# Layer-norm sums of the last block taken by TensorE straight from the data, in two PSUM banks of their own

**Profiler page.** How to read it: one execution, slowest core, us unless ns; L and a number is a source line. 1 busy time by engine, 2 the same in 40 slices (tenths; PEclk the granted TensorE clock), 3 DMA queues, 4 the chain that set the end, 5 groups by cost and what they waited for, 6 DMA issues and landing times.

```text
span 1108.4 us, 19285 instructions; the slowest of 8 cores (1098.3 to 1108.4 us)
## 1 busy us (share of the span) xinstructions
PE 991.0 (89%) x6374; PEld 650.3 (59%) x6374; DVE 613.4 (55%) x951; ACT 422.9 (38%) x781; POOL 102.8 (9%) x209
## 2 busy tenths in 40 slices
PE   7478829999999999997989899999999999899960
PEld 4245515666666666664656565666666666566640
DVE  0779791211113453244778879324555557888888
ACT  2669773334411111110234586721111112564440
POOL 2460001000000000200013000000000000000000
PEclk9789968999999999998999899999999999999995
DMA  9862218999966886798289731698979751300114
GB/s 220 210 154 68 61 39 163 200 235 228 226 147 131 163 166 145 170 186 256 74 196 170 179 93 53 141 199 221 204 174 209 149 122 23 131 1 2 54 75 178
DMA packets 54385, 161.19 MB, mean 145 GB/s; under 512 B 6032, under 2 KB 17424, under 8 KB 54288
## 3 DMA queue, kind: packets, MB, share of 16 engines
q0 software_dynamic: 17280, 62.92, 32.9%
q1 hardware_dynamic: 32976, 77.31, 24.3%
q10 hardware_dynamic: 4032, 19.73, 5.1%
HBM read 197.56 MB, written 21.10 MB: 197 GB/s over the span
## 4 chain that ended last, share of the span: by engine, by line
PE 63%; DVE 12%; DMA 11%; issue 8%; ACT 5%; DVEq 1%; ACTq 1%; POOL 0%; SPq 0%; POOLq 0%
PE ps L588 59%; DMA ffst<-wt_ffn 5%; DMA wsl<-wt_o 4%; DVE M L908 3%; ACT aT L659 2%; DMA xa<-xB 2%; DVE X L883 2%; PE ps L531 1%; DVE Xh L1016 1%; PE ps L526 1%; ACT aT L728 1%; DVE x4b L883 1%; DVE x4a L883 1%; DVE xa L883 1%; DVE S L960 1%
## 5 line engine op out<-in xcount | busy, mean ns | idle before, releaser
L588 PE MATMUL ps<-M,wsl 128*128 128x342 bf16 (+1 forms) x2304 | 341.1, 310 | 23.4 <-DVE M L908 22.5
L588 PEld LDWEIGHTS ps<-M,wsl 128*128 128x128 bf16 x2304 | 226.2, 98 | 138.1 <-issue 28.9
L588 PE MATMUL ps<-mb,wsl 128*128 128x342 bf16 (+2 forms) x1536 | 231.8, 314 | 13.6 <-ACT Xh L693 7.6
L588 PE MATMUL ps<-Xh,wsl 128*128 128x342 bf16 (+1 forms) x1536 | 222.9, 308 | 0.0
L588 PEld LDWEIGHTS ps<-mb,wsl 128*128 128x128 bf16 x1536 | 151.1, 99 | 94.8 <-issue 16.9
L588 PEld LDWEIGHTS ps<-Xh,wsl 128*128 128x128 bf16 x1536 | 149.4, 97 | 73.4 <-issue 0.2
L919 DVE TENSOR_TENSOR tmp<-ps,s_t 128x342 f32<-128x342 f32 (+1 forms) x48 | 24.6, 512 | 221.2 <-PE ps L588 178.4
L588 PE MATMUL ps<-Xh,w 128*128 128x342 bf16 (+1 forms) x768 | 112.1, 308 | 0.0
L588 PEld LDWEIGHTS ps<-Xh,w 128*128 128x128 fp8e4 x768 | 75.3, 98 | 37.3 <-issue 1.2
L659 ACT ACTIVATE aT<-xa,vec,c1mug 128x342 f32<-128x342 f32 (+1 forms) x144 | 84.9, 662 | 30.7 <-DVE M L908 19.1
L1036 DVE TENSOR_TENSOR tmp<-ps,r_t 128x342 f32<-128x342 f32 (+1 forms) x48 | 24.5, 511 | 100.6 <-PE ps L588 100.6
(11 more groups left out here) (96 smaller groups left out, 804.4 us busy)
## 6 DMA issues: line engine op xcount, KB each, us to landing
ffst<-wt_ffn SPq DMA_DIRECT2D x56, 512.0 KB, 10.8
sx<-xB SPq DMA_DIRECT2D x24, 344.0 KB, 8.2
xa<-xB SPq DMA_DIRECT2D x24, 344.0 KB, 3.5
x1s<-X ACTq DMA_DIRECT2D x12, 688.0 KB, 13.8
xp<-x1s SPq DMA_DIRECT2D x48, 172.0 KB, 5.6
wsl<-wt_r POOLq DMA_DIRECT2D x16, 512.0 KB, 10.8
wsl<-wt_k POOLq DMA_DIRECT2D x16, 512.0 KB, 10.5
wsl<-wt_v POOLq DMA_DIRECT2D x16, 512.0 KB, 10.9
```

Source lines behind the costliest of these rows:

```text
L588: mm = e.matmul(bank(key)[:, lo:W], lhs[:, k, :], rhs, start=(k == 0), stop=(k == CH - 1))
```

**Timings so far.**

| what | value |
|---|---|
| time, 3 runs | 1109.03, 1190.77, 1227.61 us |
| the profiled execution: time, span | 1109.95 us, 1108.4 us |
| granted clock, span of its eight cores | 0.946 to 0.953, 1098.3 to 1108.4 us |
| busy: TensorE, VectorE, ScalarE | 991.0, 613.4, 422.9 us (89%, 55%, 38%) |
| chain that ended last | PE 63%, DVE 12%, DMA 11%, issue 8%, ACT 5% |
| 1018.00 to 1034.00 us: TensorE, VectorE, ScalarE busy | 16.00, 9.60, 13.63 us |
| 1034.00 to 1055.00 us | 21.00, 20.58, 5.85 us |
| 1071.00 to 1090.40 us | 2.62, 18.64, 2.81 us |
| 1090.40 to 1108.40 us | 0.00, 13.01, 0.98 us |

**Task.**

```python
# x: (4, 2048, 2048) float32; every weight is 2048 x 2048
def attn(x):                       # RWKV-like time mix, then channel mix
    h = layernorm(x, ln1_g, ln1_b); hp = shift(h)
    r = sigmoid(mix(h, hp, mu_r) @ Wr.T); k = mix(h, hp, mu_k) @ Wk.T; v = mix(h, hp, mu_v) @ Wv.T
    ek = exp(u + k)
    x = x + (r * (ek * v / (ek + 1e-8))) @ Wout.T
    h2 = layernorm(x, ln2_g, ln2_b); h2p = shift(h2)
    r2 = sigmoid(mix(h2, h2p, cmu_r) @ cWr.T)
    k2 = square(relu(mix(h2, h2p, cmu_k) @ cWk.T))
    return x + r2 * (k2 @ cWv.T)

def ffn(x):                        # weights rounded to -1, 0, 1 times one scale
    scale = mean(abs(weight))
    w = clip(round(weight / (scale + 1e-10)), -1, 1) * scale
    return x @ w.T + bias

x = layernorm(x + attn(x))
out = layernorm(x + ffn(x))        # the change acts on the statistics of this layernorm
```

**Modification.** In the last block (n = 11) VectorE folds nothing more. TensorE takes each pair of slices from `x4` and each pair of squares from `sqt` with four float32 matmuls by `ones`, accumulated over eight pairs in banks 4 and 5 (`last_sums`). The groups of pairs 0 to 4 stand behind units 7, 9, 11, 13 and 15 of the last block, those of pairs 5 to 7 at the end. The f8 units now take four banks in turn instead of six, and a unit waits for what held its bank last. In the other two blocks the fold of a pair stands two slices later in VectorE's program, with the last two folds at the block's end.

```diff
@@ -69,6 +69,17 @@
 EV = eviction_counts()
 
 
+def bank_plan():
+    banks, prev, holder = [], [], {}
+    for i, key in enumerate(ORDER):
+        j = (i - U[("f8", 0, 0)]) % 4 if key[0] == "f8" else i % 6
+        banks.append(j)
+        prev.append(holder.get(j))
+        holder[j] = key
+    return banks, prev
+
+
+BANK, BEFORE = bank_plan()
 MPOS = {"r": 0, "v": 1, "k": 2}
 
 
@@ -122,7 +133,7 @@
 
 SQUARES = square_order()
 SQI = {pair: i for i, pair in enumerate(SQUARES)}
-FOLD = {pair: i for i, pair in enumerate(pair for pair in SQUARES if pair[1])}
+FOLD = {pair: i for i, pair in enumerate(pair for pair in SQUARES if pair[1] and pair[0] < 11)}
 S_SET = {3: 0, 4: 0, 5: 0, 6: 0, 7: 1, 8: 2, 9: 0, 10: 0, 11: 0}
 S_PREV = {4: 3, 5: 4, 6: 5, 9: 6, 10: 9, 11: 10}
 
@@ -239,6 +250,7 @@
     s_fk, s_fr = sem("s_fk"), sem("s_fr")
     s_rl = sem("s_rl")
     s_t1, s_pre = sem("s_t1"), sem("s_pre")
+    s_lsum, s_lsq = sem("s_lsum"), sem("s_lsq")
     s_x3b, s_x5, s_abt = sem("s_x3b"), sem("s_x5"), sem("s_abt")
     s_out = [sem(f"s_out{g}") for g in range(4)]
 
@@ -269,8 +281,14 @@
     def cr_gate(s, b):
         return b if s < SL - TAIL else s - SL + TAIL
 
+    def last_sqt(p):
+        return (FOLD[(10, 7)] + 1 + p) % 2
+
     def bank(key):
-        return ps[U[key] % 6]
+        return ps[BANK[U[key]]]
+
+    def sums(n):
+        return (ps[4], ps[5]) if n == 11 else (ps[P_SUM], ps[P_SQ])
 
     def x4(b, s0, n):
         return x4h[s0 // 8][:, b, s0 % 8:s0 % 8 + n, :]
@@ -284,12 +302,16 @@
     def wait_sum(e, n):
         if n < 3:
             e.wait_ge(s_st1, 16 * n + 15)
+        elif n == 11:
+            e.wait_ge(s_lsum, 8)
         else:
             e.wait_ge(s_st, 2 * (n - 3) + 1)
 
     def wait_sq(e, n):
         if n < 3:
             e.wait_ge(s_st1, 16 * n + 16)
+        elif n == 11:
+            e.wait_ge(s_lsq, 8)
         else:
             e.wait_ge(s_st, 2 * (n - 3) + 2)
 
@@ -544,11 +566,26 @@
             e.matmul(ps[P_SQ][:, c0:343], ones[:, :], S2[S_SET[n]][:, 0, c0:343],
                      start=True, stop=True).then_inc(s_st, 1)
 
+        def last_sums(p):
+            c0, _ = ln_cols(11)
+            e.wait_ge(s_x5, 32 + 2 * p + 2)
+            if p == 0:
+                e.wait_ge(s_ed, EV[("cv", SL - 1, 2)])
+            for k in (2 * p, 2 * p + 1):
+                mm = e.matmul(ps[4][:, c0:343], ones[:, :], x4c(2, k)[:, c0:343],
+                              start=(k == 0), stop=(k == 15))
+            mm.then_inc(s_lsum, 1)
+            e.wait_ge(s_sq, SQI[(11, p)] + 1)
+            for c in range(2):
+                mm = e.matmul(ps[5][:, c0:343], ones[:, :], sqt[:, last_sqt(p), c, c0:343],
+                              start=(p == 0 and c == 0), stop=(p == 7 and c == 1))
+            mm.then_inc(s_lsq, 1)
+
         def unit(w, s, b):
             key = (w, s, b)
             u = U[key]
-            if u >= 6:
-                e.wait_ge(s_ea if ORDER[u - 6][0] in ON_ACT else s_ed, EV[ORDER[u - 6]])
+            if BEFORE[u]:
+                e.wait_ge(s_ea if BEFORE[u][0] in ON_ACT else s_ed, EV[BEFORE[u]])
             li = LOAD[load_key(w, s, b)]
             e.wait_ge(s_w[SLOT[li]], LANDED[li])
             lhs = w8[SLOT[li]][:, s % 2, :, :] if w == "f8" else wsl[SLOT[li]][:, :, :]
@@ -617,7 +654,10 @@
                 ln_stats(9)
             if key == ("f8", 9, 2):
                 ln_stats(10)
-        ln_stats(11)
+            if key[0] == "f8" and key[2] == 2 and key[1] in (7, 9, 11, 13, 15):
+                last_sums((key[1] - 7) // 2)
+        for p in range(5, 8):
+            last_sums(p)
 
     def scalar_prog(e):
         def square1(n, g):
@@ -632,7 +672,7 @@
             wait_sum(e, n)
             if n >= 2:
                 e.wait_ge(s_z, z_count(n - 2))
-            e.activation(be[:, n % 2, c0:c1_], ps[P_SUM][:, c0:c1_], AF.Square).then_inc(s_msq, 1)
+            e.activation(be[:, n % 2, c0:c1_], sums(n)[0][:, c0:c1_], AF.Square).then_inc(s_msq, 1)
 
         def math_rstd(n):
             c0, c1_ = ln_cols(n)
@@ -707,7 +747,13 @@
                 e.wait_ge(s_x5, 16 * last[2] + last[1] + 1)
             else:
                 e.wait_ge(s_ed, EV[last])
-            if p == 0:
+            if n == 11:
+                if p < 2:
+                    e.wait_ge(s_fQ, FOLD[(10, 6 + p)] + 1)
+                else:
+                    e.wait_ge(s_lsq, p - 1)
+                dst = sqt[:, last_sqt(p), :, :]
+            elif p == 0:
                 if n in S_PREV:
                     e.wait_ge(s_st, 2 * (S_PREV[n] - 2))
                 dst = S2[S_SET[n]]
@@ -865,12 +911,12 @@
             wait_sq(e, n)
             e.wait_ge(s_msq, n + 1)
             e.scalar_tensor_tensor(al[:, n % 2, c0:c1_], be[:, n % 2, c0:c1_], -1.0,
-                                   ps[P_SQ][:, c0:c1_], ALU.mult, ALU.add).then_inc(s_var, 1)
+                                   sums(n)[1][:, c0:c1_], ALU.mult, ALU.add).then_inc(s_var, 1)
 
         def math_shift(n):
             c0, c1_ = ln_cols(n)
             e.wait_ge(s_rs, n + 1)
-            e.scalar_tensor_tensor(be[:, n % 2, c0:c1_], ps[P_SUM][:, c0:c1_], -1.0,
+            e.scalar_tensor_tensor(be[:, n % 2, c0:c1_], sums(n)[0][:, c0:c1_], -1.0,
                                    al[:, n % 2, c0:c1_], ALU.mult, ALU.mult).then_inc(s_ab, 1)
 
         def math(n):
@@ -1157,8 +1203,8 @@
         for b in range(3):
             for s in range(SL):
                 add_f8(s, b)
-                if s % 2 and s >= 3:
-                    fold4(9, "f8", b, s // 2 - 1)
+                if s % 2 and s >= 5 and b < 2:
+                    fold4(9, "f8", b, s // 2 - 2)
                 if b == 0:
                     if s == 0:
                         math_shift(7)
@@ -1179,8 +1225,10 @@
                         math_shift(8 + b)
                     if s in (13, 15):
                         z3(8 + b, b - 1, s // 2 - 6)
-            fold4(9, "f8", b, 7)
-            fold_end(9 + b)
+            if b < 2:
+                fold4(9, "f8", b, 6)
+                fold4(9, "f8", b, 7)
+                fold_end(9 + b)
         z3(10, 1, 2)
         z3(10, 1, 3)
         math(11)
```

**Predicted.** TensorE was taken to bound the last stage until it ends, VectorE after that. Sums (9.1 us) and stall (2.2) delay the last unit, putting the statistics at 1092.5 against 1090.36: about +2 us on 1109.95, quoted as 1111 us, range 1105 to 1119.

**Outcome.** The edit hardly moved the run time (+0.3%).

The changed kernel takes 1112.05 us (median of 11 runs), the kernel before 1109.5 us in as many runs taken beside it. The ratio is 1.003, with a 95% interval from 1.002 to 1.004: slower by 2 to 4 us.

The account below looks back on a forecast made before the run.

Parts of the forecast that it names:

- the tail: Last block, after the last unit: VectorE's last add at about 1083, three normalisations (9.5 us), statistics at 1092.5.
- VectorE's saving: Last block: removed folds save VectorE some 13 us, spent on waiting for a TensorE made longer by as much.
- The stall: Block 1: with four banks for six, unit 10 waits for unit 6's bank, which ScalarE evicts late; 2.2 us more.
- The sum: Last block: last unit at 1070.5 + 9.1 + 2.2 = 1081.8, statistics at 1092.5 against 1090.36; end about +2 us.
- the groups of sums: Last block: four groups of float32 matmuls with ones ahead of the last unit's end, 2.3 us each, 9.1 us.
- VectorE as the bound before: Last block before the change: TensorE ends at 1070.5; VectorE, behind with its work, reaches the statistics only at 1090.36.
- the removed folds alone: Last block: some 13 us of folds removed, without the added matmuls, would let VectorE reach the statistics near 1077.
- The other side: No stall as ScalarE frees sooner, delayed folds spare VectorE's waits for squares: statistics near 1089.5, about 1108 us; no own chance.

**Why the prediction failed on the size.**

**What decided the time.** The moment that counts is when VectorE can use the last block's sums ("the statistics"), since the 18 us behind it didn't change. It hangs on the end of TensorE's last unit plus a tail of VectorE. The change shortened the tail by 9.0 us, from 19.88 to 10.87, and moved the last unit by 13.4 us: 9.2 for the four groups of float32 sum matmuls that now stand ahead of it (2.30 us each), and 4.24 for the step from six banks to four. That leaves 4.42 us more on a core where TensorE's clock fell behind its stall and 2.74 us on one where it didn't, and the time rose from 1109.5 to 1112.05 us, ratio 1.003 [1.002, 1.004]. So the expected gain of VectorE was eaten by the sums, and the measured slowdown comes from the banks: with six banks given back to the first two blocks, and all else as changed, the ratio to the kernel before was 0.9996 [0.9981, 1.0011] and the statistics came 0.18 us later than before in the stage instead of 4.42.

**Where VectorE's saving went: right in kind.** I said that VectorE's saving would be spent on waiting for a longer TensorE. The trace shows it waiting 28.0 us for evictions, where it had waited 0.0 us for them and 15.9 us for squares (3.8 now), and reaching the statistics 10.87 us after the last unit; I had 10.7 (one add, then three normalisations). With 30 of the 32 sum matmuls cut to 16 columns, the last unit and the statistics both came earlier, by 5.27 and 5.28 us.

**The stall: right in place, the size wrong. This is the step that failed.** I gave the fewer banks 2.2 us, for one wait of unit 10 in block 1 until ScalarE has evicted unit 6. The wait is there, 2.40 us on all eight cores: the eviction ended 2.14 us after the sums, against 2.16 in the trace before, and another 0.24 us passed until TensorE's next matmul. But behind it the granted clock fell on six of the eight (on the slowest core to 0.51 for 3.5 us), which cost 1.68 us more, and for which my sum had no term: those cores needed 127.37 us for the stretch from the stage's first 80 matmuls to the statistics, the two without the dip 125.69. The remaining 0.16 us stand in the 224 matmuls behind the gap (32.64 us without a dip, 32.48 without a gap). The term was 4.24 us, nearly twice mine. With six banks there was neither the wait nor the lower clock on any of the eight cores. Which cores get the lower clock behind the same wait stays open.

**The sum.** It put the statistics at 1092.5 us against 1090.36 before, +2.1 us, where the stage shows 4.42. The difference is, but for rounding, 2.04 of the stall, 0.1 of the groups of sums (9.20 for 9.1) and 0.17 of the tail. Between the sum and the quoted time I also lost a microsecond: 2 us on 1109.95 is 1112, and I wrote 1111. What I had written as absolute moments (1081.8, 1092.5) came out at 1081.56 and 1092.43 by luck of the core: its stage had begun 2.3 us earlier than that of the kernel before.

**VectorE as the bound before: wrong.** I read the trace before as VectorE being late with a backlog that alone set the end. The backlog was there (it added the last two slices 4.73 us after the last one was evicted), but its start was tied to the last unit: the last fold of squares but two waited for a square that ScalarE computes behind the last eviction. It waited only 0.34 us, so by estimate a last unit that came earlier would have gained no more than that, but one that comes later counts in full. With four banks alone in the kernel before, the last unit came 6.04 us later and so did the statistics, nothing hidden, and the ratio of the times was 1.005 [1.0032, 1.0068]. For the same reason the claim that the removed folds alone would bring the statistics to 1077 doesn't stand, though it wasn't tried: of the 13 us only what lies behind the last unit counts, and with the changed kernel's tail of 10.87 they would, by estimate, come at 1081.35.

**The other side.** As the way to a faster kernel I had named that ScalarE gets free sooner, so that no stall comes, and that the later folds spare VectorE its waits for squares; the statistics would then come 0.9 us sooner than before. ScalarE did not get free sooner (2.14 us after the sums, before 2.16), and with six banks, where no stall came, they were still 0.18 us later than before. And the later folds did nothing: alone in the kernel before they gave a ratio of 0.9999 [0.9987, 1.0011] and the same 122.95 us in the stage.

**What to carry to other kernels.**

Work taken off the engine that finishes last counted here only for the part that stood behind its last input; work put on the engine that makes this input counted in full. Measure both from that input, and from a fixed point of the stage, since cores start a stage microseconds apart. Before buffers are taken from a pipeline, find the longest wait of the engine that frees them and count the units that must fit into it; a short stall of TensorE may then cost its clock as well, here 1.7 us on top of 2.4.

**What the hardware showed that I had not expected.**

- TensorE had run without a gap at a granted clock of 1.00, and an idle gap of 2.40 us was followed by the lower level (0.51 over 3.5 us in the changed kernel, 0.53 over 3.4 us in the one with narrow sums) on 18 of the 24 cores of the three kernels that had it: six of eight, four of eight, eight of eight. Behind a gap of 1.65 us it was on none of eight. The Trainium skill, TensorE: Matmul & The Clock Gate, section "What's actually happening", says of a kernel's start that the number of slow matmuls varies from run to run with where the first one falls. That the same gap has or hasn't a dip from core to core would fit it, but no run here shows what decides it.
- Apart from the dip the stage repeats to about 0.01 us over the eight cores of an execution: 122.95 before (122.94 to 122.96 with the later folds alone), 127.37 or 125.69 after. A difference of 0.2 us can be read there, where the whole time varies by a few microseconds.
- A float32 matmul by `ones` takes 0.575 us at 342 columns (1.15 us for two) and still 0.20 us at 16 (0.80 us for four).
